# Projection passes from last to first, first chunk prepared from the staging area, first gate inputs loaded early

### Which function is being tuned?

```python
q = silu(causal_conv4(xn @ Wq.T) + bq); k = silu(causal_conv4(xn @ Wk.T) + bk); v = silu(causal_conv4(xn @ Wv.T) + bv)
a = sigmoid(xn @ Wa.T + ba)               # decay, one per head and value row
beta = sigmoid(xn @ Wb.T + bb)            # one per head
for t in range(512):                      # per sequence and head, S is 128 x 128, S = 0 at first
    S = a_t[:, None] * S - beta_t * (S @ k_t - v_t)[:, None] * k_t[None, :]
    o_t = S @ q_t
g = sigmoid(xn @ Wg.T)
y = x + (layernorm(o) * ln_g + ln_b) * g @ Wo.T + ffn(xn)
```

### What does the change do?

The projection's passes run from the last tokens to the first, so that after the last pass the staging area holds the tokens of chunks 0 and 1. Chunk 0's products are made straight from the staged keys and queries. Its first four blocks of decays, values and suffixes are copied from the staging area to VAS inside the chip, where before they came from device memory; for that the staging tiles of values and decays swap places in the arena. The keys and queries of chunks 0 and 1 are still loaded from device memory, now by SyncE and in pieces: block keys of chunk 0 when the stores of queries and block decays have landed, queries of chunk 0 after GB, then all of chunk 1. XG and WGA are loaded ahead of the projection. The products of the zero state at the start, 64 small ones of 128 by 64 from G2, become 8 of 512 columns from zeroed PT32, and G2 is not cleared any more. The diff, without the places where only an argument's name changes:

```diff
@@ -155,9 +155,12 @@
 
         W4 = take(4 * 2 * H * DH).rearrange("p (x c n) -> p x c n", x=4, c=2)
         after_w4 = pos[0]
-        KQSTf, KBST, VSTf = take(PSC * 2 * C * NP), take(PSC * C * NP), take(PSC * C * NP)
-        ASTf, SFSTf, EST = take(PSC * C * NP), take(PSC * C * NP), take(PSC * 7 * NP)
+        KQSTf, KBST = take(PSC * 2 * C * NP), take(PSC * C * NP)
+        VAS_AT = pos[0]
+        ASTf, VSTf, SFSTf = take(PSC * C * NP), take(PSC * C * NP), take(PSC * C * NP)
+        EST = take(PSC * 7 * NP)
         KQST = KQSTf.rearrange("k (l p e t) -> k p l e t", p=NP, e=2, t=BL)
+        KQST_CHUNKS = KQSTf.rearrange("k (l p e t) -> k l p e t", p=NP, e=2, t=BL)
         VST = VSTf.rearrange("v (l p t) -> v p l t", p=NP, t=BL)
         AST = ASTf.rearrange("v (l p t) -> v p l t", p=NP, t=BL)
         ACC_AT = pos[0]
@@ -309,6 +312,13 @@
             dst = VST[:, pp] if x >= 2 * NQ // 3 else KQST[:, pp, :, 1 - x // 4, :]
             return dst, ACC[:, x % NACC].rearrange("p h b (l t) -> p (h b) l t", t=BL)
 
+        FIRST_KQ, FIRST_KB = KQST_CHUNKS[:, 0:NB], KBST[:, 0:C * NP].rearrange("k (p t) -> k p t", p=NP)
+        FIRST_VAS = arena[:, VAS_AT:VAS_AT + 3 * PSC * C * NP].rearrange("v (r l x) -> v l r x", r=3, x=BP)
+
+        def first_values(engine, m):
+
+            engine.dma_start(VAS[:, m].rearrange("v r p t -> v r (p t)"), FIRST_VAS[:, m]).then_inc(vas_in[m], 16)
+
         def items_of(m, nxt):
             return [x for x in PREP_AT[m] if nxt or x in IN_LAST]
 
@@ -370,11 +380,24 @@
             for stored in base_stored:
                 sp.wait_ge(stored, 16 * NX // 2 + 16)
             sp.wait_ge(beta_stored, 16 * B)
+            sp.wait_ge(xnT_stored, 16)
+
+            xn_v = xnT_d.rearrange("p (k b n) -> p k b n", k=2, b=B)
+
+            def load_xg(col):
+                sp.dma_start(XG.rearrange("p k (b n) -> p k b n", b=B), xn_v[:, :, :, bass.ds(col, 128)]).then_inc(xg_in, 16)
+
+            def load_wga(q):
+                sp.dma_start(WGA, wg_v[:, :, DH * 4 * q:DH * (4 * q + 2)]).then_inc(wga_in, 16)
+
+            load_xg(128 * (NCH - 1) + HALO)
+            load_wga(0)
+
             with sp.Fori(0, NPC) as c:
-                two = bass.ds(c * PSC, PSC)
-                blocks = bass.ds(c * (PSC * NB), PSC * NB)
+                two = bass.ds(c * -PSC + PSC * (NPC - 1), PSC)
+                blocks = bass.ds(c * (-PSC * NB) + PSC * NB * (NPC - 1), PSC * NB)
                 sp.wait_ge(kb_stored, c * 16 + 16)
-                sp.dma_start(KBST, beta_d[bass.ds(c, 1), :].to_broadcast([128, PSC * NP * C])).then_inc(beta_in, 16)
+                sp.dma_start(KBST, beta_d[bass.ds(c * -1 + (NPC - 1), 1), :].to_broadcast([128, PSC * NP * C])).then_inc(beta_in, 16)
 
                 def store_decays(hf):
                     x = slice(BP // 2 * hf, BP // 2 * (hf + 1))
@@ -433,22 +456,33 @@
                     dst = g_d[at(n), 32 * NP * 4 * w:32 * NP * 4 * (w + 1)].rearrange("o (a j r x) -> (o j) a r x", a=8, j=4, r=32)
                     sp.dma_start(dst[j], src.rearrange("r (a z) -> a r z", z=64)[:, :, 0:8]).then_inc(g_stored[w], 16)
 
-            for stored in a_stored + sf_stored + [kq_stored, kb_stored, v_stored, e_stored]:
-                sp.wait_ge(stored, 16 * NPC + 16)
+            sp.wait_ge(kc_ready, 3)
+            sp.wait_ge(kb_stored, 16 * NPC + 16)
+            for m in range(2, 4):
+                first_values(sp, m)
+
+            def load_block_keys(c):
+                sp.dma_start(EX[c].rearrange("v r p -> v (r p)"), e_d[c:c + 1].rearrange("s v x -> v (s x)")).then_inc(e_in[c], 16)
+                sp.dma_start(KB[c].rearrange("k p t -> k (p t)"), kb_d[c:c + 1].rearrange("s k x -> k (s x)")).then_inc(kb_in[c], 16)
+
+            def load_first_kq(c):
+                sp.dma_start(KQf[c], kq_d[c:c + 1].rearrange("s k x -> k (s x)")).then_inc(kq_in[c], 16)
+
+            sp.wait_ge(kq_stored, 16 * NPC + 16)
+            sp.wait_ge(e_stored, 16 * NPC + 16)
+            load_block_keys(0)
+            for b in range(2):
+                sp.wait_ge(gb_in[b], 16)
             sp.wait_ge(job_full, NPC * NJ)
             sp.wait_ge(a_full, NPC * H // 2)
             sp.wait_ge(xnT_stored, 16)
-
-            xn_v = xnT_d.rearrange("p (k b n) -> p k b n", k=2, b=B)
-
-            def load_xg(col):
-                sp.dma_start(XG.rearrange("p k (b n) -> p k b n", b=B), xn_v[:, :, :, bass.ds(col, 128)]).then_inc(xg_in, 16)
-
-            def load_wga(q):
-                sp.dma_start(WGA, wg_v[:, :, DH * 4 * q:DH * (4 * q + 2)]).then_inc(wga_in, 16)
-
-            load_xg(128 * (NCH - 1) + HALO)
-            load_wga(0)
+            load_first_kq(0)
+            sp.wait_ge(pa_full, 1)
+            sp.wait_ge(pd_full, 3)
+            load_block_keys(1)
+            load_first_kq(1)
+            for stored in a_stored + sf_stored + [v_stored]:
+                sp.wait_ge(stored, 16 * NPC + 16)
 
             def load_outputs(c):
                 sp.dma_start(OCf[c % 2].rearrange("v (s x) -> v s x", s=4), o_d[4 * c:4 * c + 4].rearrange("s v l x -> v s (l x)")).then_inc(oc_in[c % 2], 16)
@@ -617,7 +651,6 @@
             nc.gpsimd.memset(Xf[0], 0.0).then_inc(zeros, 1)
             for stored in a_stored + sf_stored + [kq_stored, kb_stored, v_stored, e_stored]:
                 pool.wait_ge(stored, 16 * NPC + 16)
-            nc.gpsimd.memset(G2, 0.0).then_inc(zeros, 1)
 
             def chunk(n, i, c, nxt, nxt2, early):
                 d = 1 - c
@@ -768,25 +801,10 @@
                 silu(NQ - 1)
 
             act.wait_ge(silu_done, NPC * NQ + NACC)
-            for stored in (kq_stored, kb_stored):
-                act.wait_ge(stored, 16 * NPC + 16)
-            act.wait_ge(job_full, NPC * NJ)
-            act.wait_ge(a_full, NPC * H // 2)
-            act.wait_ge(xnT_stored, 16)
-
-            def load_keys(n):
-                act.dma_start(KB[n].rearrange("k p t -> k (p t)"), kb_d[n:n + 1].rearrange("s k x -> k (s x)")).then_inc(kb_in[n], 16)
-                act.dma_start(KQf[n], kq_d[n:n + 1].rearrange("s k x -> k (s x)")).then_inc(kq_in[n], 16)
-                act.dma_start(EX[n].rearrange("v r p -> v (r p)"), e_d[n:n + 1].rearrange("s v x -> v (s x)")).then_inc(e_in[n], 16)
-
-            def load_values(m):
-                act.dma_start(VAS[:, m].rearrange("v r p t -> v (r p t)"), vas_d[:, m:m + 1].rearrange("v l r x -> v (l r x)")).then_inc(vas_in[m], 16)
-
-            load_keys(0)
-
-            def key_copy(c, L, half):
-
-                kb = KB[c]
+            act.wait_ge(kb_step, NPC * 8)
+
+            def key_copy(kb, L, half):
+
                 if L == 4:
                     src, dst = kb.rearrange("k p (i o t) -> k i o p t", i=2, t=4)[:, half], PTL.rearrange("k (o p t) -> k o p t", p=NP, t=4)
                 elif L == 8:
@@ -806,34 +824,38 @@
                     dst = G2[:, 512 * which:512 * (which + 1)]
                 nc.scalar.copy(dst, src).then_inc(pa_done, 1)
 
-            act.wait_ge(kb_in[0], 16)
-            key_copy(0, 4, 0)
+            key_copy(FIRST_KB, 4, 0)
             evac("g0", 0, 0, 1)
             act.wait_ge(pa_done, 1)
             for s in range(4):
                 rows = r_d[0:1, 520 * s:520 * s + 32 * 2072].rearrange("o (r x) -> (o r) x", x=2072)[:, 0:512]
                 act.dma_start(rows, G0[s:128:4, 0]).then_inc(r_stored, 16)
             act.wait_ge(pd_full, 1)
-            key_copy(0, 16, 0)
+            key_copy(FIRST_KB, 16, 0)
             act.wait_ge(pd_full, 2)
-            key_copy(0, 8, 0)
-            load_values(0)
+            key_copy(FIRST_KB, 8, 0)
+            act.wait_ge(kc_ready, 3)
+            act.wait_ge(a_ready, NPC * 4)
+            act.wait_ge(sf_step, NPC * NSF)
+            act.wait_ge(kb_stored, 16 * NPC + 16)
+            for m in range(2):
+                first_values(act, m)
             act.wait_ge(r_stored, 64)
             for j in range(4):
                 src = r_d[0:1, 16576 * j:16576 * j + 32 * 520].rearrange("o (r x) -> (o r) x", x=520)[:, 0:512]
                 dst = g_d[0:1, 0:32 * NP * 4].rearrange("o (a j r x) -> (o j) a r x", a=8, j=4, r=32)
                 act.dma_start(dst[j], src.rearrange("r (a z) -> a r z", z=64)[:, :, 0:8]).then_inc(g_stored[0], 16)
-            for stored in a_stored + sf_stored + [v_stored, e_stored]:
+            for m in range(4):
+                act.wait_ge(vas_in[m], 16)
+            for stored in a_stored:
                 act.wait_ge(stored, 16 * NPC + 16)
             act.wait_ge(g_stored[0], 64)
             for m in range(2):
                 act.dma_start(GB[:, m].rearrange("v p s e t -> v (p s e t)"),
                               g_d[0:1, 32 * NP * m:32 * NP * (m + 1)].to_broadcast([128, 32 * NP])).then_inc(gb_in[m], 16)
-            load_values(1)
-            load_keys(1)
-            for m in range(2, 4):
-                load_values(m)
-            act.wait_ge(zeros, 5)
```

(34 more changed lines are left out.)

### What did one profiled run look like?

How to read it: one execution, slowest core, us unless ns; L and a number is a source line. 1 busy time by engine, 2 the same in 40 slices (tenths; PEclk the granted TensorE clock), 3 DMA queues, 4 the chain that set the end, 5 groups by cost and what they waited for, 6 DMA issues and landing times.

```text
span 2375.3 us, 61546 instructions
## 1 busy us (share of the span) xinstructions
PE 2071.1 (87%) x21890; PEld 1575.9 (66%) x21890; DVE 1897.3 (80%) x4382; ACT 1239.1 (52%) x2692; POOL 522.0 (22%) x577
## 2 busy tenths in 40 slices
PE   6999999999994788888888888888887887866999
PEld 4444788888884667667667766666766766742666
DVE  4222699999995788988888988888988988977776
ACT  4000577777772556555555655655655545523332
POOL 0000044444442112221221212222221211221000
PEclk9999999999996899999898989989998988877999
DMA  7000177777779566666666566566666556566440
GB/s 267 9 9 9 62 255 255 255 255 255 264 264 347 182 235 205 214 200 224 208 202 229 188 213 224 192 212 225 205 212 216 194 171 198 187 227 265 178 160 19
DMA packets 229473, 468.45 MB, mean 197 GB/s; under 512 B 48432, under 2 KB 172328, under 8 KB 199640
## 3 DMA queue, kind: packets, MB, share of 16 engines
q1 hardware_dynamic: 222920, 450.91, 54.8%
q10 hardware_dynamic: 6240, 13.86, 1.6%
q0 software_dynamic: 48, 0.16, 0.0%
HBM read 316.36 MB, written 149.57 MB: 196 GB/s over the span
## 4 chain that ended last, share of the span: by engine, by line
PE 49%; DVE 27%; issue 14%; ACT 7%; DMA 2%; DVEq 1%; ACTq 1%; POOL 0%; POOLq 0%; SPq 0%
DVE arena L1081 10%; PE PS L1520 8%; PE PS L1680 5%; PE PS L1596 4%; PE PS L1534 4%; PE PS L1506 4%; PE PS L1387 3%; PE PS L1460 3%; DVE arena L1172 3%; PE PS L1559 3%; ACT arena L856 2%; PE PS L1547 2%; DVE arena L1187 2%; DVE arena L1180 2%; PE PS L1410 2%
## 5 line engine op out<-in xcount | busy, mean ns | idle before, releaser
L1410 PE MATMUL PS<-arena 128*128 x2048 | 463.7, 386 | 1.8 <-DVEq L1066 1.0
L1081 DVE SCALAR_TENSOR_TENSOR arena<-PS,SM,arena 128x256 f32<-128x256 f32 x1152 | 452.9, 478 | 15.5 <-ACT arena L725 15.5
L1410 PEld LDWEIGHTS PS<-arena 128*128 128x128 f32 x2048 | 383.4, 188 | 82.1 <-DVE arena L1081 6.5
L1520 PE MATMUL PS<-arena 128*128 128x128 f32 x1920 | 317.4, 315 | 39.2 <-ACT arena L864 37.5
L1520 PEld LDWEIGHTS PS<-arena 128*128 128x128 f32 x1920 | 267.6, 216 | 77.8 <-ACT arena L864 56.4
L856 ACT ACTIVATE arena<-arena 128x128 f32<-128x128 f32 x960 | 306.8, 396 | 0.0
L631 POOL TENSOR_TENSOR arena<-arena 128x256 f32<-128x256 f32 x128 | 114.6, 895 | 873.2 <-DVE arena L1187 873.2
L725 ACT ACTIVATE arena<-PS,SM 128x256 f32<-128x256 f32 x384 | 209.8, 565 | 88.9 <-PE PS L1410 84.1
L1506 PE MATMUL PS<-ident,arena 128*128 128x128 f32 x960 | 172.7, 309 | 28.3 <-ACT arena L856 27.1
L1126 DVE TENSOR_TENSOR arena<-arena,PS 128x512 f32<-128x512 f32 x192 | 127.5, 685 | 75.4 <-PE PS L1559 71.6
L873 ACT COPY arena<-PS 128x256 f32<-128x256 f32 x240 | 89.6, 373 | 187.2 <-PE PS L1520 184.3
(11 more groups left out here) (135 smaller groups left out, 3170.9 us busy)
## 6 DMA issues: line engine op xcount, KB each, us to landing
arena<-g_d SPq DMA_DIRECT2D x126, 1024.0 KB, 5.6
arena<-vas_d SPq DMA_DIRECT2D x124, 384.0 KB, 3.3
vas_d<-arena SPq DMA_DIRECT2D x32, 1024.0 KB, 11.4
kq_d<-arena SPq DMA_DIRECT2D x8, 4096.0 KB, 11.5
arena<-kq_d SPq DMA_DIRECT2D x14, 2048.0 KB, 8.2
arena<-beta_d SPq DMA_DIRECT2D x8, 2048.0 KB, 9.2
kb_d<-arena SPq DMA_DIRECT2D x8, 2048.0 KB, 10.3
vas_d<-arena SPq DMA_DIRECT2D x8, 2048.0 KB, 12.5
```

What stands on the lines that cost most here:

```text
L1081: nc.vector.scalar_tensor_tensor(acc, raw[:, :, i:i + PT_], CW[:, w, i, hh:hh + 1], acc, ALU.mult, ALU.add).then_inc(job_free if i == TAPS ...
L1410: ins = mm(dst.rearrange("p (b n) -> p b n", b=B), W4[:, w, kt, DH * h:DH * (h + 1)], XNT[:, kt, :, bass.ds(c * PT_ + (HALO - halo), halo ...
L1520: ins = mm(bank(7)[:, 128 * gi:128 * (gi + 1)].rearrange("v (l x) -> v l x", l=NB), STR[:, s % 2, gi, :], KQ[d][:, :, p0:p0 + 2].rearrange ...
```

### How long did it take before?

| | before |
|---|---|
| median of 3 runs | 2372.58 us (2368.91 to 2380.48) |
| profiled execution, its own time | 2377.0 us |
| its span | 2375.3 us |
| granted TensorE clock, mean | 0.922 |
| TensorE busy | 2071.1 us (87%) |
| VectorE busy | 1897.3 us (80%) |
| ScalarE busy | 1239.1 us (52%) |
| last matmul of the projection ends | 722.4 us from the span's start |
| last silu of the projection ends | 726.9 us |

### What was expected?

Transfers and the chain through them were taken to bound the gap between projection and recurrence; first state reads at 768 to 774 in place of 789, less 0 to 2 us, save 15 to 20 us, 17 likely: 2356 us, range 2345 to 2368.

### What happened to the run time?

The edit hardly moved the run time (-0.41%).

| | before | after |
|---|---|---|
| median of 20 runs each | 2379.12 us | 2369.24 us |
| profiled execution, its own time | 2377.0 us | 2367.24 us |
| its span | 2375.3 us | 2365.5 us |
| granted TensorE clock, mean | 0.922 | 0.921 |
| last matmul of the projection ends | 722.4 us | 722.3 us |

The ratio of after to before is 0.9959, with a 95% interval of 0.9944 to 0.9975: 9.8 us of 2379, a small gain. The three runs at the top are among the 20 of the kernel before, whose median lies 6.5 us above theirs. One execution of the changed kernel took 3982 us; it is left out of the ratio. The projection ends at the same time as before and what follows the first state read differs by 1.1 us, so nearly the whole difference lies in the gap between them.

A forecast was written before the change was run, and what follows sets the result against it.

The forecast's parts named there:

- That transfers bound the gap: Between projection and recurrence no engine is full; transfers and the chain of waits through them set the time.
- That the chunk would start near 749: Start of chunk 0, after state clearing, zero products and last stores: 749 in place of 763.85, 15 us earlier.
- That the late loads would start at 751 and let the first reads go at 768 to 774: Chunks 0 and 1: 6.4 MB of keys and queries at about 370 GB/s take 17 us; first state reads previously at 789.
- That WGB would land in time and give up to 6.83 us: Gate weights in chunk 0, no longer queued behind 5 MB on one queue, end TensorE's wait: up to 6.83 us more.
- The rival on record: Late loads at 230 GB/s need 28 us, holding first reads until 790 at half clock: 2376 us; no chance of its own.

### Why was the prediction wrong?

The prediction was 2356 us, 17 us saved, with a range of 2345 to 2368 us and 0.72 on a gain over 0.5%. The kernel took 2369.24 us, 9.8 us less than before, which is within 0.5%. The direction and the place were right, the size was not. Of the 13 us by which the time lies above the forecast, some 7 us are saving that didn't come; the other 6.5 us are the kernel before, which was 2372.58 us in the three runs that the forecast started from and 2379.12 us in all 20.

**The main cause of the measured gain.** The landmark is the first state read, the matmuls of chunk 0 that need the last of the loads. It comes 10.9 us earlier (778.5 in place of 789.4), and the rest of the program takes about as long as before (1587.0 and 1585.9 us). Two things make the 10.9 us, each tried without the other. In the kernel before, holding the 3.2 MB of chunk 1's keys, queries and decays until the gate weights WGB (256 KB) had landed brought the first read 6.4 us forward. In the changed kernel, letting its last 5.2 MB of keys and queries go without their wait for GB (chunk 0's products, broadcast, 2 MB) left 4.9 us. That is the share of the rest of the change, the early preparation from the staging area above all; what the early gate inputs and the fewer zero products add to it was not told apart. The last transfer that the read depends on lands only 1.8 us earlier than before (777.7 in place of 779.5). What changed is what stands behind it: 9.9 us of gate tiles, transposes, corrections and update before, 0.8 us after, since those now run while the bulk moves. The whole times agree with this but can't show its parts: the first of the two kernels took 0.9988 of the time before (0.9966 to 1.0010), the second 0.9973 (0.9949 to 0.9997).

Not all of a gain at the first read lasts. Some 40 us on, when chunk 2's queries are loaded, holding the bulk was worth 4.7 us, the rest of the change 5.2 us and both 9.5 us. Where TensorE had waited for the bulk its granted clock was at the lower level (0.50 from 778 to 784, with and without the early preparation), and the 8 matmuls of the first read took 2.07 us, against 1.16 us in the kernel before at 0.98. That the clock makes the whole of the loss was not shown.

**That transfers bound the gap: right.** With 1 MB of queries left out of the loads the first read moved by 2.9 us; 1 MB at 370 GB/s is 2.8 us. With two gate stores on another queue the wait that the profile had named went, and the read waited for the queries instead, 0.6 us earlier.

**That the chunk would start near 749: 4 us off.** It started at 752.9. Two things ended near 752: the zero products, at 752.4, and the regrouping of chunk 0's products, at 751.6, behind which GB is issued. The copy of these products to device memory and its regrouping still go through ScalarE's queue while the last stores fill the transfer engines: issuing them took 5.67 and 5.81 us, and before the change 4.70 and 3.40 us. The zero products were mis-sized too. The prediction took twice 3.8 us for 8 matmuls at half clock, from gate tiles whose 3.78 us are two matmuls; at half clock 8 would be 15 us. They took 8.76 us, because the granted clock rose from 0.50 to 1.00 near 747, after TensorE had been at work without a break since 743.6. So the clock made up by luck for most of the slip.

**That the late loads would start at 751 and let the first reads go at 768 to 774: the step that failed.** The forecast had all 6.4 MB under way from 751, at 370 GB/s, for 17 us. But SyncE issues 5.2 MB of them only when GB has landed, and GB was itself issued at 752 and took 7.2 us among the other transfers. So the 5.2 MB began at 759.4, 8 us late. They (5344 KB) needed 17.7 us, to 777.1, where 370 GB/s would have been 15 us, and the first read came at 778.5. Nor would an earlier start have given the missing microseconds. With that wait taken out the bulk was issued nearly 10 us earlier and ended 3 us earlier, because the engines had hardly any room, and the first read came 6.0 us later. The forecast counted 17 us of transfers from an assumed start, where the sum of all bytes in the gap sets their end. That sum hardly changed: from 724 to 778 the engines' share was 0.96 at 339 GB/s before and 0.98 at 345 GB/s after.

**That WGB would land in time and give up to 6.83 us: right in effect, wrong in reason.** The reason given was that WGB no longer stands behind 5 MB on one queue. That was not what freed it. In the kernel before, with the 3.2 MB moved to the other queue, WGB landed at 779.9, and with them issued 0.9 to 1.8 us after WGB, at 780.2. It landed early only where the bulk was held back until WGB had landed or nearly so: at 760.1 in the changed kernel, at 770.0 in the kernel before with the bulk held. On its own queue 2 MB stood ahead of it in the changed kernel and 3.1 MB in the other three; issuing it ahead of those was not tried. The Trainium skill, "DMA: Bandwidth & Descriptors", section "Issuing engines are not separate DMA queues", says that transfers issued by different engines run on the same 16 DMA engines and interleave; these runs agree, at 779.5 and 779.9 us for one queue and two. The same page, section "Queues, rings and completion order", says that each engine takes turns between its queues packet by packet. The runs don't refute that, but they show how little it is worth here: WGB's 256 KB, with the 2 MB of GB ahead of them on their queue, took 21.3 us beside 5.2 MB on the other.

**The rival on record** had the late loads run at 230 GB/s and the first reads at 790, with the clock at half. The 5.2 MB by themselves ran at about 310 GB/s (17.7 us), between that and the 370 of the forecast, and the engines moved 343 to 428 GB/s in all. The low clock did come, 0.50 from 772 to 784, but the first read came at 778.5. The chances were the weaker part of the forecast. A gain under 11.9 us had 0.28 in all, although the trace of the kernel before had the transfer engines full nearly throughout the gap (a share of 0.59 from 754 to 760 was the only slack of size), and 0.75 MB less to move within it, XG and WGA.

### What carries over to other kernels?

In a gap in which the transfer engines are full, as here, reordering hardly shortens the transfers; it decides how much work is left when they end. Look for the small transfer that lands last and has the longest work behind it (here 256 KB with 9.9 us), and hold the bulk back until it has landed, by a wait: here that gave 6 us, and another queue or an issue up to 1.8 us ahead of the bulk gave nothing. Where a load's issue hangs on another's landing, forecast the landing from the bytes ahead of it, not from the time at which the engines get ready.

### What did the runs show of the hardware?

A small transfer was not served quickly for being small or on another queue than the bulk. WGB, 256 KB in rows of 1 KB, took 7.0 us with 2 MB of GB ahead of it on its queue and 1.2 MB on the other; with 5.2 MB on the other queue too, issued 2.1 to 3.6 us ahead of it, it took 21.3 us. In the kernel before, with 3.2 MB on the other queue, it took 17.5 us, whether they were issued 2.0 to 2.9 us ahead of it or 0.9 to 1.8 us after it, and 8.1 us with them held back until it had landed; there 3.1 MB stood ahead of it on its own queue. GB, in rows of 8 KB and issued just ahead of WGB, landed at 762.7 and 766.4 where WGB took 21.3 us. Whether the size of the rows makes the difference was not tried.

A transfer between two places on chip takes up the transfer engines too. In the stretch from 742 to 748, in which the four copies of 384 KB from the staging area run among the last stores, the share was 1.03 at 333 GB/s, against 1.10 at 378 before the change; the part of the copies in it was not told apart.
